# Attention plus a grouped 1x1 convolution: all 32 key tiles in split form, the exponentials handed over one PSUM bank at a time

### Which function is being tuned?

```python
def layer0(x, wq, bq, wk, bk, wv, bv, wo, bo):      # x is 4 x 512 x 64 x 64, fp32
    xf = x.reshape(b, c, n)                          # n = 4096 positions, c = 512
    q = jnp.einsum('oc,bcn->bon', wq, xf) + bq[:, None]     # 128 channels each
    k = jnp.einsum('oc,bcn->bon', wk, xf) + bk[:, None]
    v = jnp.einsum('oc,bcn->bon', wv, xf) + bv[:, None]
    energy = jnp.einsum('bci,bcj->bij', q, k)
    attn = jax.nn.softmax(energy, axis=-1)
    out = jnp.einsum('bcj,bij->bci', v, attn)
    out = jnp.einsum('oc,bcn->bon', wo, out) + bo[:, None]
    return out.reshape(b, c, h, w) + x

def layer1(x, wc):                                   # wc is 4 x 128 x 128
    xr = jnp.transpose(x, (0, 2, 3, 1)).reshape(B, H, W, 4, 128)
    out = jnp.einsum('bhwij,ijk->bhwik', xr, wc)
    return jax.nn.gelu(x + out.reshape(B, H, W, 512).transpose(0, 3, 1, 2), approximate=False)
```

### Which lines change?

All four tiles of every four take the split form: the full-precision tile, its exponential and its copy of the values go away. ScalarE, VectorE's rest and VectorE's sum go by banks of 512, so that a bank of `p_ps` can be refilled when it has been read. The rests lie in a ring of three tiles, and a rest waits for the product with the values three tiles back. At the boundary the maximum now comes ahead of the total, the sum's columns and broadcast come behind the maximum's, the product of pair 14 with the values is no longer held back, the copy of the reciprocals moves behind the next period's first exponential, and an exponential of one element follows the copy of the maximum.

```diff
             def values(p, g):
-                pe.wait_ge(p_lo_done, PAIRS * g + p + 1)
-                i = SPLIT * (p // 2)
-                if p % 2 == 0:
...
-                    pe.matmul(pv_ps[:, :], v_nat[:, p // 2, :], odd_nat[:, :], start=False,
-                              stop=(p == LAST)).then_inc(pv_done, 1)
+                for h in range(2):
+                    i = 2 * p + h
+                    pe.wait_ge(p_lo_done, TILES * g + i + 1)
+                    split_product(pv_ps[:, :], v_lo[:, i, :], v_hi[:, i, :], p_lo[:, i % RING, :],
+                                  p_hi[:, p % 2, h, :], start=(i == 0), stop=(i == TILES - 1))\
+                        .then_inc(pv_done, 1)
...
-                    if 0 < p and (p < LAST or not ahead):
+                    if p:
...
                 if y:
-                    pe.wait_ge(xy_loaded[1], 16 * g)
-                    pe.wait_ge(sums_done, PAIRS * (g + 1))
-                    layer2(1, g - 1, x_raw, y_ps[1])
-                sum_columns(g)
-                if y:
-                    pe.wait_ge(xy_loaded[2], 16 * g)
-                    layer2(2, g - 1, x_raw, y_ps[2])
+                    pe.wait_ge(sums_done, TILES * (g + 1))
+                    for c in (1, 2):
+                        pe.wait_ge(xy_loaded[c], 16 * g)
+                        layer2(c, g - 1, x_raw, y_ps[c])
                 if ahead:
                     max_transpose(g + 1)
-                sum_broadcast(g)
-                if ahead:
-                    max_broadcast(g + 1)
                 if y:
...
                     layer2(3, g - 1, x_raw, y_ps[3])
                 if ahead:
+                    max_broadcast(g + 1)
+                sum_columns(g)
...
+                sum_broadcast(g)
+                if ahead:
-                    values(LAST - 1, g)
                     values(LAST, g)
...
             def exp_hi(p, g, first):
...
-                    act.activation(even_hi[:, 0, :], s_sb[:, 0, 0, :], ACT.Exp)
+                    act.activation(p_hi[:, 0, 0, :], s_sb[:, 0, 0, :], ACT.Exp)
+                    if not first:
+                        sum_copy(g - 1)
...
-                elif p % 2 == 0:
-                    act.activation(even_hi[:, :, :], s_sb[:, p, :, :], ACT.Exp)
                 else:
-                    act.activation(odd_hi[:, :], s_sb[:, p, 0, :], ACT.Exp)
+                    act.activation(p_hi[:, p % 2, :, :], s_sb[:, p, :, :], ACT.Exp)
...
             def exp_whole(p, g, first):
...
-                    act.wait_ge(sums_done, PAIRS * g + p)
-                act.activation(p_ps[:, :, :], s_sb[:, p, :, :], ACT.Exp).then_inc(exps_done, 1)
-                if p % 2:
-                    act.activation(odd_nat[:, :], s_sb[:, p, 1, :], ACT.Exp).then_inc(expn_done, 1)
+                for h in range(2):
+                    i = 2 * p + h
+                    if not first or p:
+                        act.wait_ge(sums_done, TILES * g + i - 1)
...
+                    act.activation(p_ps[:, h, :], s_sb[:, p, h, :], ACT.Exp).then_inc(exps_done, 1)
...
-                if y:
-                    layer2(0, g - 1, x_raw, y_ps[0])
                 if ahead:
...
                     save(LAST, g + 1)
                 if y:
-                    layer2(1, g - 1, x_raw, y_ps[1])
-                    layer2(2, g - 1, x_raw, y_ps[2])
-                sum_copy(g)
+                    for c in range(CT):
+                        layer2(c, g - 1, x_raw, y_ps[c])
                 if ahead:
                     max_copy(g + 1)
-                if y:
-                    layer2(3, g - 1, x_raw, y_ps[3])
+                    act.activation(warm[:, :], ones[:, :], ACT.Exp)
...
+            def rest_of_split(p, h, g, first):
+                i = 2 * p + h
+                dve.wait_ge(exps_done, TILES * g + i + 1)
+                if not first or i >= RING:
+                    dve.wait_ge(pv_done, TILES * g + i - RING + 1)
+                dve.tensor_tensor(p_lo[:, i % RING, :], p_ps[:, h, :], p_hi[:, p % 2, h, :].bitcast(fp32),
+                                  ALU.subtract).then_inc(p_lo_done, 1)
+
+            def running_sum(i, g):
+                if i < 2:
+                    dve.tensor_copy(sum_sb[:, i, :], p_ps[:, i, :]).then_inc(sums_done, 1)
                 else:
...
+                    dve.wait_ge(sums_done, TILES * g + i - 1)
+                    dve.tensor_tensor(sum_sb[:, i % 2, :], p_ps[:, i % 2, :], sum_sb[:, i % 2, :],
+                                      ALU.add).then_inc(sums_done, 1)
...
-                    rest_of_split(p, g)
-                    running_sum(p, g)
+                    for h in range(2):
+                        rest_of_split(p, h, g, first)
+                        running_sum(2 * p + h, g)
...
-                total(g)
                 if ahead:
                     running_max(LAST, g + 1)
                     fold_max(g + 1)
-                reciprocal(g)
+                total(g)
                 if ahead:
                     max_columns(g + 1)
+                reciprocal(g)
                 normalise(g, first)
```

More of the change, by code:

```diff
@@ L30, in attention_conv_kernel @@
     LAST = PAIRS - 1
-    SPLIT = 3
+    TILES = 2 * PAIRS
+    RING = 3
     START = CT
@@ L41, in attention_conv_kernel @@
               for part in ("hi", "lo")]
-    v_dram = [nc.dram_tensor(f"v_{part}_scratch", [G, P, SPLIT * P], fp32, kind="Internal").ap()
+    v_dram = [nc.dram_tensor(f"v_{part}_scratch", [G, P, QC], fp32, kind="Internal").ap()
               for part in ("hi", "lo")]
-    vn_dram = nc.dram_tensor("v_nat_scratch", [G, P, P], fp32, kind="Internal").ap()
     ctx = ExitStack()
@@ L78, in attention_conv_kernel @@
         k_lo = sb("k_lo", [P, N], fp32r)
-        v_nat = sb("v_nat", [P, CHUNKS, P])
-        v_hi = sb("v_hi", [P, SPLIT * CHUNKS, P], fp32r)
-        v_lo = sb("v_lo", [P, SPLIT * CHUNKS, P], fp32r)
+        v_hi = sb("v_hi", [P, TILES, P], fp32r)
+        v_lo = sb("v_lo", [P, TILES, P], fp32r)
         q_hi = sb("q_hi", [P, QC], fp32r)
@@ L85, in attention_conv_kernel @@
         stage_lo = sb("stage_lo", [P, QC], fp32r)
[L86 to L92, removed]
+        p_hi = sb("p_hi", [P, 2, 2, QC], fp32r)
+        p_lo = sb("p_lo", [P, RING, QC], fp32r)
         max_sb = sb("max_sb", [P, 2, QC])
@@ L97, in attention_conv_kernel @@
         sum_sb = sb("sum_sb", [P, 2, QC])
+        warm = sb("warm", [P, 1])
         rsum_col = sb("rsum_col", [P, PT])
         rsum_all = sb("rsum_all", [P, QC])
-        a_sb = sb("a_sb", [P, QC])
         a_hi = sb("a_hi", [P, QC], fp32r)
@@ L149, in attention_conv_kernel @@
         v_hi_done = sem("v_hi_done")
-        v_nat_done = sem("v_nat_done")
         v_lo_done = sem("v_lo_done")
@@ L164, in attention_conv_kernel @@
         exps_done = sem("exps_done")
-        expn_done = sem("expn_done")
         p_lo_done = sem("p_lo_done")
@@ L214, in spill_v @@
                 sp.wait_ge(v_lo_done, n + 1)
-                sp.dma_start(v_dram[0][n], stage_hi[:, 0:SPLIT * P].bitcast(fp32)).then_inc(v_spilled, 16)
-                sp.dma_start(v_dram[1][n], stage_lo[:, 0:SPLIT * P].bitcast(fp32)).then_inc(v_spilled, 16)
-                sp.dma_start(vn_dram[n], stage_nat[:, :]).then_inc(v_spilled, 16)
+                sp.dma_start(v_dram[0][n], stage_hi[:, :].bitcast(fp32)).then_inc(v_spilled, 16)
+                sp.dma_start(v_dram[1][n], stage_lo[:, :].bitcast(fp32)).then_inc(v_spilled, 16)
             def load_q(m):
@@ L235, in reload_v @@
                 t = n % CHUNKS
-                sp.wait_ge(pv_done, PAIRS * (n - t - 1) + 2 * t + 2)
-                sp.wait_ge(v_spilled, 48 * (n - CHUNKS + 1))
-                part = slice(SPLIT * t, SPLIT * (t + 1))
+                sp.wait_ge(pv_done, TILES * (n - t - 1) + 4 * t + 4)
+                sp.wait_ge(v_spilled, 32 * (n - CHUNKS + 1))
+                part = slice(PT * t, PT * (t + 1))
                 sp.dma_start(v_hi[:, part, :].rearrange("p a c -> p (a c)").bitcast(fp32), v_dram[0][n])\
@@ L294, in period @@
                 if g == G - 1:
-                    sp.wait_ge(expn_done, CHUNKS * g + 1)
+                    sp.wait_ge(exps_done, TILES * g + 4)
                     sp.dma_start(x_last, x_v[:, g // CHUNKS, :, t * QC:(t + 1) * QC])\
@@ L470, in period @@
                         scores(p, g + 1)
-                    if 0 < p and (p < LAST or not ahead):
+                    if p:
                         if p == 1 and y:
                             pe.wait_ge(a_done, g)
-                        if new_v is not None and p % 2:
-                            pe.wait_ge(v_loaded[p // 2], 48 * new_v)
+                        if new_v is not None and (p % 2 or p == LAST):
+                            pe.wait_ge(v_loaded[p // 2], 32 * new_v)
                         values(p - 1, g)
@@ L514, in period @@
                 if ahead:
+                    max_broadcast(g + 1)
+                sum_columns(g)
+                if ahead:
```

(83 more changed lines are left out.)

17 lines of the change are left out of this document (1 added, 16 removed).

### What did one profiled run look like?

How to read it: one execution, slowest core, us unless ns; L and a number is a source line. 1 busy time by engine, 2 the same in 40 slices (tenths; PEclk the granted TensorE clock), 3 DMA queues, 4 the chain that set the end, 5 groups by cost and what they waited for, 6 DMA issues and landing times.

```text
span 2342.5 us, 29445 instructions
## 1 busy us (share of the span) xinstructions
PE 2161.3 (92%) x9260; PEld 1590.5 (68%) x9260; DVE 1802.0 (77%) x1810; ACT 1895.9 (81%) x2367; POOL 1413.6 (60%) x711
## 2 busy tenths in 40 slices
PE   7998999999999999999999999999999888988886
PEld 6876777777776777777777777677776655665653
DVE  3387787987777887778798778888778778877774
ACT  3477888888888898888888888889888778887875
POOL 3376555677555577655567755557765555666553
PEclk9999999999999999999999999999999999999999
DMA  4111122113332112213332222211433110011110
GB/s 166 55 53 62 63 88 83 63 66 124 112 130 89 67 66 79 79 63 106 129 125 75 80 71 81 88 66 57 142 105 119 45 45 18 27 45 45 45 54 36
DMA packets 109826, 182.40 MB, mean 78 GB/s; under 512 B 12625, under 2 KB 32081, under 8 KB 109777
## 3 DMA queue, kind: packets, MB, share of 16 engines
q1 hardware_dynamic: 109776, 181.72, 23.4%
HBM read 108.27 MB, written 73.40 MB: 78 GB/s over the span
## 4 chain that ended last, share of the span: by engine, by line
PE 44%; ACT 25%; issue 16%; DVE 11%; POOL 3%; DMA 0%; ACTq 0%; DVEq 0%; POOLq 0%; SPq 0%
ACT p_ps L616 11%; DVE sum_sb L849 6%; ACT even_hi L606 5%; PE s_ps L369 5%; PE s_ps L370 4%; PE s_ps L371 4%; PE pv_ps L411 4%; ACT odd_nat L618 3%; PE p_ps L415 3%; PE s_ps L428 3%; PE pv_ps L369 3%; PE pv_ps L370 2%; PE pv_ps L371 2%; PE w_ps L369 2%; PE w_ps L371 2%
## 5 line engine op out<-in xcount | busy, mean ns | idle before, releaser
L749 POOL TENSOR_TENSOR s_sb<-s_sb,max_all 128x1024 f32<-128x1024 f32 x480 | 1138.9, 2406 | 0.0
L823 DVE TENSOR_TENSOR max_sb<-s_ps,max_sb 128x1024 f32<-128x1024 f32 x480 | 583.5, 1216 | 48.1 <-ACT s_sb L593 47.5
L616 ACT ACTIVATE p_ps<-s_sb 128x1024 f32<-128x1024 f32 x512 | 524.2, 1024 | 113.6 <-DVE sum_sb L849 105.8
L593 ACT ACTIVATE s_sb<-s_ps 128x1024 f32<-128x1024 f32 x512 | 526.0, 1027 | 93.1 <-PE s_ps L371 45.9
L849 DVE TENSOR_TENSOR sum_sb<-p_ps,sum_sb 128x1024 f32<-128x1024 f32 x480 | 583.0, 1215 | 0.0
L746 POOL TENSOR_TENSOR s_sb<-s_sb,max_all 128x512 f32<-128x512 f32 x64 | 81.2, 1289 | 825.5 <-ACT max_all L626 825.5
L369 PE MATMUL s_ps<-q_hi,k_lo 128*128 128x512 f32 x1024 | 462.2, 451 | 45.5 <-DVE max_sb L823 26.4
L838 DVE TENSOR_TENSOR even_lo<-p_ps,even_hi 128x1024 fp32r<-128x1024 f32 x256 | 313.5, 1225 | 157.3 <-ACT p_ps L616 157.3
L371 PE MATMUL s_ps<-q_hi,k_hi 128*128 128x512 f32 x1024 | 406.6, 397 | 0.9 <-issue 0.9
L370 PE MATMUL s_ps<-q_lo,k_hi 128*128 128x512 f32 x1024 | 406.5, 397 | 0.0
L369 PEld LDWEIGHTS s_ps<-q_hi,k_lo 128*128 128x128 f32 x1024 | 195.0, 190 | 166.0 <-DVE max_sb L823 90.6
(11 more groups left out here) (120 smaller groups left out, 3149.2 us busy)
## 6 DMA issues: line engine op xcount, KB each, us to landing
x_raw<-in_x_dram SPq DMA_DIRECT2D x220, 256.0 KB, 3.9
out_dram<-x_raw SPq DMA_DIRECT2D x124, 256.0 KB, 2.1
s_sb<-in_x_dram SPq DMA_DIRECT2D x9, 1024.0 KB, 9.2
q_hi_scratch<-stage_hi SPq DMA_DIRECT2D x31, 256.0 KB, 2.0
q_lo_scratch<-stage_lo SPq DMA_DIRECT2D x31, 256.0 KB, 2.3
q_hi<-q_hi_scratch SPq DMA_DIRECT2D x31, 256.0 KB, 2.9
q_lo<-q_lo_scratch SPq DMA_DIRECT2D x31, 256.0 KB, 3.1
k_hi_scratch<-stage_hi SPq DMA_DIRECT2D x24, 256.0 KB, 2.0
```

The costliest lines, as they stand in the source:

```text
L593: act.activation(s_sb[:, p, :, :], s_ps[:, p % 2, :, :], ACT.Copy).then_inc(s_saved, 1)
L616: act.activation(p_ps[:, :, :], s_sb[:, p, :, :], ACT.Exp).then_inc(exps_done, 1)
L749: pool.tensor_tensor(s_sb[:, p, :, :], s_sb[:, p, :, :], max_all[:, None, :].broadcast_to([P, 2, QC]), ALU.subtract)\
L823: dve.tensor_tensor(max_sb[:, :, :], s_ps[:, p % 2, :, :], max_sb[:, :, :], ALU.max)\
```

### How long did it take before?

| what | value |
|---|---|
| time, median of 3 | 2344.75 us |
| profiled execution: own time, span | 2344.31 us, 2342.5 us |
| busy: PE, ACT, DVE, POOL | 2161.3, 1895.9, 1802.0, 1413.6 us |
| granted TensorE clock, mean | 0.983 |
| chain that ended last | PE 44%, ACT 25%, issue 16%, DVE 11% |
| idle of DVE before `even_lo`, put to ACT's `p_ps` | 157.3 us in 256 |
| idle of DVE before `a_sb` (the division), put to the last product with the values | 180.1 us of 183.1 |
| idle of ACT before `p_ps`, put to DVE's `sum_sb` | 105.8 us of 113.6 |
| one step of the chain of waits: an fp32r matmul of 128x512 | 0.23 us |
| the same for a full fp32 matmul with the values | 0.86 us |
| ScalarE's table load ahead of a period's first exponential | 1.28 us |

### Faster or slower?

The kernel now needs 2.4% more time.

The kernel takes 2401.09 us after the change (median of 4 runs, 2399.99 to 2404.93), against 2344.72 us before in the same runs: 1.0242 times as long, with an interval of 1.0224 to 1.026. The profiled execution has a span of 2397.9 us, 55.4 us more than before.

What follows compares the result with a forecast made beforehand. VectorE was taken to become the bound. 24 projecting periods at about 2 us and eight others at about 0.7 made about 54 us more; taking a little less gave 2392 us, range 2340 to 2440.

Steps and rivals of the forecast that it cites:

- The direction and the total: Whole kernel: slower, 2392 us, 2340 to 2440; chances 0.84 slower by over 0.2%, 0.05 within 0.2%, 0.11 faster by over 0.2%.
- each period that projects: Projecting periods, counted as 24: 2.8 us more, 2 saved, 1.3 more, so about 2 us longer each.
- The stall of the last rest: End of a projecting period: TensorE awaits the last projection, scores pair 15, then multiplies pair 14; VectorE's last rest waits 1.3 us.
- The loop: Loop over pairs, first rest to end of last sum: VectorE becomes the bound, about 59 us against 56.2, about 2.8 more.
- The boundary: Between loops, 13.2 us before: table load hidden, total out of the maximum's way, moved copy gives some back; 2 us saved.
- The periods without projections: The eight periods that do not project: about 0.7 us longer each, 8 x 0.7 in the sum.
- The halving of VectorE's operations: VectorE in the loop: every pair becomes four halves and a maximum, about 3.6 us, making VectorE the bound.
- a little for waits: VectorE's halves in the loop: with waits, 0.61 us each in 4 x 0.61 + 1.18, against 0.60 from start to start.

### Why was the prediction right, and which of its terms were not?

**The main cause.** The kernel became slower, by 56 us, because of one place in 23 periods, all that project but the first (which has no output layer to compute). There TensorE stands still for 3.1 us (2.25 before the change) until the last projection has been finished by VectorE, and the change has put the product of pair 14 with the values, which was held back until after the boundary before, behind that wait. With this product alone put ahead of the wait, and every other part of the change kept, the kernel took 2310.6 us instead of 2401.1, and so 1.4% less than before the change; 82 of these 90 us lie in the 23 periods (1581.9 instead of 1664.1 us), and 6.5 in the seven without projections: four of these took 67.7 to 67.9 us as changed, at a granted clock of 0.97, and all seven took 66.1 or 66.2 at 1.00 with the product ahead. With the part of the output layer that waits put behind the product instead, it took 2310.8 us.

**Three terms, one root.** A projecting period takes 72.2 us as changed and 68.7 with the product ahead. Of these 3.5 us, 1.7 are TensorE's clock: with TensorE given useless matmuls in the wait, the period took 70.5 us; in the trace of the change the matmuls behind the wait ran at a granted clock of 0.53, nearly all at 1.2 GHz, after an idle stretch. The first of the 23 periods bears this out within the changed kernel itself: TensorE waited 3.09 us there, the clock stayed at 1.00, and the period took 70.6 us. Another 1.0 us is the ring of three: with the last rest alone given a place of its own, the period took 71.2 us where the clock fell and 69.5 where it did not (72.2 - 71.2, or 70.5 - 69.5). The remaining 0.8 us (69.5 - 68.7) is the product's own place in the row of TensorE's work, by the difference of two kernels in which the clock stayed up and the last rest waited for nothing; no run takes it apart further. The Trainium skill, in the page "TensorE: Matmul & The Clock Gate", section "Part 1: The HAM clock gate", says that the engine's clock is let through or halved according to how busy it has been. The trace agrees in so far as the matmuls at 0.53 stand behind 3.11 us in which TensorE did nothing.

**The direction and the total were right**: 2392 us was forecast, 2401 measured. The sum that led there was right only in part, and its errors partly cancelled. It had about 2 us for each period that projects, or 46 for the 23, which became 70 us longer; and it had 6 us more for the eight without projections, which became 18 us shorter. That the total came out within 9 us of the measured time is in part luck.

**The stall of the last rest, forecast at 1.3 us a projecting period, was the mis-sized term.** The mechanism was the one forecast: the output layer waits for the last projection, the scores come next, the product after them, and the ring holds the rest back. Its size was 3.2 us in VectorE's timeline. The prediction gives no working for its 1.3 us, but most of what it missed is the clock. Where the clock stayed up, VectorE sat idle for 1.81 us ahead of its last rest (in the first of the 23 periods; 1.73 with the useless matmuls), and for 3.11 where it fell: the output layer's matmuls behind the wait then took 2.99 us, against 1.64 in the kernel before at the full clock, after a wait of 2.25 us. The prediction had no term for the clock, although 7 of the 23 periods before the change already had a granted clock of 0.98 and were longer than the rest, most of them by 1.5 us.

**The loop, forecast at 2.8 us longer, was 1.7 longer.** The halves run at 0.60 us from start to start with no added cost of waits: a pair takes 3.52 us against the assumed 3.6. From the first rest to the end of the last sum the loop takes 61.1 us in one projecting period, 57.9 without the 3.2 of the stall, against 56.2 before.

**The boundary, forecast at 2 us shorter, was worth 1.2.** With the old boundary put back, in all but the Gelu of the output layer's first quarter and the place of pair 14's product, on the kernel that has that quarter behind the product, the time rose from 2310.8 to 2343.3 us, 1.2 us a period. Reading it from the mean period of 69.4 us before had set the old boundary at 13.2 us. Most projecting periods before took 68.8, which leaves 12.6; those of 70.3 are the ones with the lower granted clock.

**The periods without projections, forecast at 0.7 us longer, became shorter.** Seven of them took 469.7 us instead of 478.1: before the change all seven had a granted clock of 0.97 or 0.98 and took 68.2 to 68.4 us, after it three had 1.00 and took 66.1 or 66.2, four 0.97 and 67.7 to 67.9. The last period, which computes no scores, took 48.6 instead of 58.0. The sum had no term for that last period: there VectorE had waited about 1.1 us for `p_ps` ahead of nearly every rest, and with banks handed over one at a time its operations mostly follow each other every 0.60 us. This is also what the change is worth where it is not held up. The halving of VectorE's operations, which the forecast made the bound, does not make the kernel slower: with all the halves in place and only the stall removed, it took 2310.6 us against 2344.5 before. But the halving does not make the projecting periods faster either: at the full clock they take 68.7 us in both kernels. Of the 35 us that the span is shorter with the stall removed, 12 lie in the 23 projecting periods, where the clock no longer falls, 15 in the seven without projections and 10 in the last.

What stays open is why the clock falls after some idle stretches and not after others of the same length.

### What carries over to other kernels?

When work that had been held back until after a boundary is put back in line, look at which waits now stand ahead of it on its in-order engine; the queue's order decides, not the engine's load. A ring as short as the reach of the pipeline carries one engine's wait to another within a period. And an idle stretch on TensorE is to be priced with the matmuls behind it at the lower clock, if rows show that it falls there; filling the stretch with work that was due anyway, the product of pair 14, cost nothing here and kept the clock at its full level.

### What did the runs show of the hardware that was not expected?

Matmuls that nobody reads made the kernel 42 us faster (2401.1 to 2359.3 us): about 1.7 us for each of 23 periods, as TensorE stayed at its full clock across the wait (a granted clock of 1.00 in each of the 23).

Idle stretches of nearly the same length had different ends. In the changed kernel one of 3.09 us was followed by matmuls at full speed and one of 3.08 us, two periods later, by matmuls at the lower clock. With the last rest in a place of its own, one of 3.07 us was followed by matmuls at full speed and one of 3.11 us by matmuls at the lower clock; with the projections a pair earlier, after 2.39 and 2.40 us, they ran at the lower clock in one period and at the full one in the other. The same program so has periods of two lengths, 69.5 and 71.2 us, or 69.1 and 70.8.

An operation of VectorE on 512 columns costs 0.60 us from start to start, one on 1024 about 1.14: halving an operation adds 0.06 us, while the recorded durations, 0.68 and 1.22 us, would say 0.14. The distances are those of the trace before the change; the forecast had added a little for waits, which did not come. The Trainium skill, in the page "VectorE: DVE Perf Modes", section "The TRN2 errata — SBUF-src ops pay a fixed extra latency per instruction", says that VectorE's instructions with a source in SBUF pay a fixed cost each, so that many small ones pay it often; the rests and sums here read one operand from SBUF and one from PSUM. The trace agrees in kind, but most of that cost lies under the instruction before it here, and the distance between starts is what counts in a full loop.
